# Second-layer experts: halves of weights, inputs and gated activations as 16-bit floats instead of rounded 32-bit words

## The chip, the cores and the metric

The kernel runs on the eight NeuronCores of one Trainium2 chip, every core with the same program. The metric is the device time of one execution in microseconds (us), that of the slowest core. Engines are called as in the profile: PE is TensorE (matmul), PEld its weight loads, DVE is VectorE, ACT is ScalarE, POOL is GpSimd, SP is SyncE, which here only issues DMAs.

## What is computed

Two transformer layers over 128 sequences of 64 tokens of width 128, in 32-bit floats. Each layer adds a gated cross-attention and then a gated mixture of experts to the running `x`. The change lies in the second layer's experts, of which this is the core:

```python
combine = jnp.zeros((T, E), xf.dtype).at[jnp.arange(T)[:, None], topk_idx].add(tw)   # 6 of 32 experts a token
def expert_step(acc, inp):
    gu, dn, c = inp
    g = xf @ gu[:I].T
    u = xf @ gu[I:].T
    o = jax.nn.silu(g) * u @ dn.T
    return (acc + c[:, None] * o, None)
routed, _ = jax.lax.scan(expert_step, jnp.zeros_like(xf), (experts_gate_up, experts_down, combine.T))
sh = jax.nn.silu(xf @ shared_gate_w.T) * (xf @ shared_up_w.T)
shared_out = sh @ shared_down_w.T
```

`xf` is the layer-normed input, 32 experts have an inner width of 64, and a shared expert has 128. All experts are computed for all tokens and weighted by `combine`.

## The kernel before

**Stages.** Every core computes the first layer's attention for all 8192 tokens (`attention`, because the first layer's routing needs all scores), then the first layer's experts for its own 1024 tokens (`first_ffn`), the second layer's attention weights (`delay_weights`), and then `second_layer` for its 1024 tokens, which stand as two groups of 512 columns.

**Split products.** To get 32-bit accuracy out of fast matmuls, an operand is kept as a high half and a low half: ACT copies the value into the narrower type (high), and POOL or DVE subtracts that from the value (low). A product is then three matmuls: high by high, low weight by high input, high weight by low input. The first layer holds its halves as 16-bit floats (F16: `x16`, `WH`, `WL`, `XH`, `XL`, `HH`, `HL`). The second layer's experts hold theirs as rounded 32-bit words (F32R): the weights `WFH` and `WFL`, the normed input `e_XH` and `e_XL`, and the gated activations `f_hh` and `f_hl`, in three places of a ring each.

**Weights.** `WFH` and `WFL` hold 17 expert pairs (the 16 pairs of the 32 experts and the shared expert) of 384 columns each: 128 for gate, 128 for up, 128 for down. They are loaded and split two pairs at a time during the first layer's attention: ACT writes `WFH` (line 429), POOL writes `WFL` (line 491), nine instructions each, in among the attention's own work.

**The expert loop.** It goes over N2 = 34 pairs (17 for each of the two column groups). For pair n:

- PE `up(n)` (line 1388): three matmuls for the gate bank, three for the up bank, 128x512 each.
- ACT `silu(n)` (line 1453), then DVE `gate(n)` multiplies by the up bank into `f_au` (line 1609; the first nine on POOL, line 1501, while DVE does the routing).
- POOL `weight(n)` multiplies by the routing weights `CB` into `f_ac` (line 1512). `CB` comes from DRAM by DMA. The shared expert has no weight. POOL may be nine products ahead of `low`.
- ACT `high(n)` copies into `f_hh` (line 1461), DVE `low(n)` subtracts into `f_hl` (line 1613).
- PE `down(n)` (line 1399): three matmuls that accumulate into the output bank of the group.

The order on each engine is written out by hand. PE runs 14 `up`s ahead, then `up(n+14)` and `down(n)` in turn, and when the `up`s have run out, 14 `down`s alone. ACT alternates `high(n)` and `silu(n+14)`; DVE alternates `gate(n+12)` and `low(n)`. `high(n)` waits until `down(n-3)` has freed its place in the ring. So a chain can close on itself: down, gate matmuls of the next up, silu, high, low, and down again.

Of the kernel before, what the change touches and what calls it, by code (L numbers as in the profile page):

```python
# [4 lines left out]

F32 = mybir.dt.float32
F32R = mybir.dt.float32r
F16 = mybir.dt.float16
BF16 = mybir.dt.bfloat16
I32 = mybir.dt.int32  # L10
# [7 lines left out]
TG = 512  # L18
# [21 lines left out]
PAIRS = E1 // 2 + 1  # L40
# [5 lines left out]
TO = T // CORES  # L46
# [23 lines left out]
def need(eng, sem, n):  # L70

    if n <= START:
        return
    eng.wait_ge(sem, n)
# [7 lines left out]
def group(i):  # L82

    return bass.ds(i * TG, TG)


def has(j):

    return 0 <= j < G
# [7 lines left out]

def attention(nc, sem, P, W, xg, cg, X, SC, STATS, WR, WH, WL, WFH, WFL, ins, scratch):


    with ExitStack() as ctx:
# [39 lines left out]
        chunks = [slice(k, min(k + CHUNK1, PAIRS)) for k in range(0, PAIRS, CHUNK1)]  # L141
# [8 lines left out]
        def steps(body):  # L150
            for i in range(-4, G + 2):
                for t in range(TPG):
                    body(i, t, TPG * i + t)

        def tile(n):
            return 0 <= n < TILES

        def raw(k):
            pairs = chunks[k]
            return WR[:, k % 2, 0:(pairs.stop - pairs.start) * 3 * 128].rearrange("p (k c) -> p k c", c=3 * 128)  # L160
# [187 lines left out]
        def _(act):  # L348
# [68 lines left out]
            def body(i, t, n):  # L417
# [9 lines left out]
                if t == 0 and 0 <= k < len(chunks):  # L427
                    act.wait_ge(raw_loaded[k % 2], 16 * (k // 2 + 1))
                    nc.scalar.activation(WFH[:, chunks[k]], raw(k), ACT.Copy).then_inc(wf_hi, 1)
                q = i - FIRST - 2  # L430
# [23 lines left out]
        @block.gpsimd  # L454
        def _(pool):
            def x_low(j):
                pool.wait_ge(x_hi, j + 1)
                nc.gpsimd.tensor_tensor(x16[:, j % XRING, 1], xg[:, j % 2, :], x16[:, j % XRING, 0],  # L458
                                        ALU.subtract).then_inc(x_lo, 1)

            def c_low(j):
                pool.wait_ge(c_hi, j + 1)
                nc.gpsimd.tensor_tensor(c16[:, j % 2, 1], cg[:, j % 2, :], c16[:, j % 2, 0],
                                        ALU.subtract).then_inc(c_lo, 1)

            def halves(n):
                e = ES[:, n % ERING]
                pool.wait_ge(exped, n + 1)
                need(pool, summed, n - ZRING + 1)
                nc.gpsimd.tensor_tensor(zh[:, n % ZRING], e[:, :, 0:L // 2], e[:, :, L // 2:L], ALU.add).then_inc(halved, 1)  # L470

            def scale_v(n):
                b, j, t = n % 2, n // TPG, n % TPG
                pool.wait_ge(v_out, 2 * j + 2)
                pool.wait_ge(inverted, n + 1)
                need(pool, pv_done, n - 1)
                if n == 0:
                    pool.wait_ge(zeroed, 3)
                nc.gpsimd.tensor_tensor(VV[:, b, :, :, 0:3:2].rearrange("p u q g e d -> p (u q) g (e d)"),  # L479
                                        v32[:, j % VRING, 2 * t:2 * t + 2].rearrange(  # L480
                                            "p b (q g) e d -> p (b q) g (e d)", g=2),
                                        rz[:, b].rearrange("p (q g) -> p q g", g=2).unsqueeze(3).to_broadcast(
                                            [128, HB, 2, 2 * DH]), ALU.mult).then_inc(v_scaled, 1)

            def body(i, t, n):
                if t == 2 and has(i + 3):
                    x_low(i + 3)
                k = i - 1
                if t == 1 and 0 <= k < len(chunks):
                    pool.wait_ge(wf_hi, k + 1)  # L490
                    nc.gpsimd.tensor_tensor(WFL[:, chunks[k]], raw(k), WFH[:, chunks[k]].bitcast(F32),
                                            ALU.subtract).then_inc(wf_lo, 1)
                q = i - FIRST - 2
                if t == 1 and 0 <= q < 2:
                    pool.wait_ge(w_hi, q + 1)
                    nc.gpsimd.tensor_tensor(WL[:, q], WR[:, q, 0:WC0], WH[:, q],
                                            ALU.subtract).then_inc(w_lo, 1)
                if tile(n - 1):
                    scale_v(n - 1)
                if t == 0 and has(i + 2):  # L500
                    c_low(i + 2)
                if tile(n + 1):
                    halves(n + 1)

            steps(body)
# [729 lines left out]

def second_layer(nc, sem, P, W, X, S, WFH, WFL, ins, we_dram, c_dram, out):


    with ExitStack() as ctx:
        def sb(name, shape, dt):  # L1240
            return ctx.enter_context(nc.sbuf_tensor(name, shape, dt))
# [3 lines left out]
        RA, RC, RH = LEAD + 3, 9, 3  # L1245
        CQ, RB = 2, 6
        NC = (PAIRS - 1) // CQ
        N2 = GO * PAIRS
        XH, XL = sb("e_XH", [128, TO], F32R), sb("e_XL", [128, TO], F32R)
        ag = sb("ag", [128, GO, TG], F32)  # L1250
        sq = sb("e_sq", [128, GO, TG], F32)
        xn = sb("e_xn", [128, GO, TG], F32)
# [7 lines left out]
        uc = sb("f_up", [128, 2, TG], F32)  # L1260
        au = sb("f_au", [128, RA, TG], F32)
        ac = sb("f_ac", [128, RC, TG], F32)
        hh = sb("f_hh", [128, RH, TG], F32R)
        hl = sb("f_hl", [128, RH, TG], F32R)
        o32 = sb("f_out", [128, GO, TG], F32)

        loaded = [sem("e_loaded0"), sem("e_loaded1")]
# [18 lines left out]
        def pair(n):  # L1286
            return n // PAIRS, n % PAIRS
# [5 lines left out]
        def product(n):  # L1293

            return au[:, n % RA, :] if pair(n)[1] == PAIRS - 1 else ac[:, n % RC, :]

        def need_gated(eng, n):

            if n >= EARLY:
                eng.wait_ge(gated, n - EARLY + 1)  # L1300
            elif n >= 0:
                eng.wait_ge(gated_early, n + 1)
# [31 lines left out]
        def _(pe):  # L1334
# [38 lines left out]
            def up(n):  # L1373
# [7 lines left out]
                for bank, col, done in ((BG[s], 0, g_done), (BU[s], 128, u_done)):  # L1381
                    if done is u_done:
                        if n < EARLY + 2:
                            need(pe, u_copied, n - 1)
                        else:
                            pe.wait_ge(gated, n - 1 - EARLY)
                    for m, (w, x) in enumerate(((WFH, XH), (WFL, XH), (WFH, XL))):
                        last = nc.tensor.matmul(bank, w[:, k, col:col + 128], x[:, group(b)],  # L1388
# [3 lines left out]
            def down(n):  # L1392
# [4 lines left out]
                pe.wait_ge(lo, n + 1)  # L1397
                for m, (w, h) in enumerate(((WFH, hh), (WFL, hh), (WFH, hl))):
                    last = nc.tensor.matmul(BY[b], w[:, k, 256:384], h[:, s, :],  # L1399
# [90 lines left out]
        @block.gpsimd  # L1490
        def _(pool):
            def low(j):
                pool.wait_ge(x_hi, j + 1)
                nc.gpsimd.tensor_tensor(XL[:, group(j)], xn[:, j, :], XH[:, group(j)].bitcast(F32),
                                        ALU.subtract).then_inc(x_lo, 1)

            def gate(n):
                s = n % 2
                pool.wait_ge(silu_done, n + 1)
                pool.wait_ge(u_copied, n + 1)  # L1500
                nc.gpsimd.tensor_tensor(au[:, n % RA, :], sg[:, s, :], uc[:, s, :], ALU.mult).then_inc(gated_early, 1)  # L1501

            def weight(n):
                b, k = pair(n)
                if k == PAIRS - 1:
                    return
                m = NC * b + k // CQ
                if k % CQ == 0:
                    pool.wait_ge(c_loaded[m % RB], 32 * (m // RB + 1))
                need_gated(pool, n)  # L1510
                need(pool, lo, n - RC + 1)
                nc.gpsimd.tensor_tensor(ac[:, n % RC, :], au[:, n % RA, :], CB[:, m % RB, k % CQ, :],  # L1512
                                        ALU.mult).then_inc(weighted, 1)

            for j in range(GO):
                low(j)
            for n in range(EARLY):
                gate(n)
            for n in range(N2):
                weight(n)  # L1520

        @block.vector
        def _(dve):
# [86 lines left out]

            def low(n):
                dve.wait_ge(hi, n + 1)
                nc.vector.tensor_tensor(hl[:, n % RH, :], product(n), hh[:, n % RH, :].bitcast(F32),  # L1613
                                        ALU.subtract).then_inc(lo, 1)

            def result(b):
# [7 lines left out]
            n = alternate(0, choose_groups)  # L1624
# [149 lines left out]
def program(nc, ins, out):  # L1774
    with ExitStack() as ctx:
# [4 lines left out]
        def sb(name, shape, dt):  # L1780
            return ctx.enter_context(nc.sbuf_tensor(name, shape, dt))
# [9 lines left out]
            "centre16": [128, 128], "w16h": [128, 3 * 128], "w16l": [128, 3 * 128], "xi": [128, XC], "gl": [128, E0],  # L1791
            "one_rows": [128, 128], "bias_rows": [128, XC], "v_rows": [128, 128], "woh": [128, XC], "wol": [128, XC]}.items()}
        X = sb("X", [128, TO], F32)
        WFH = sb("WFH", [128, PAIRS, 3 * 128], F32R)
        WFL = sb("WFL", [128, PAIRS, 3 * 128], F32R)
        V = {n: sb("v_" + n, [128, 128], F32) for n in ("wq1T", "wk1T", "L1_xattn_Wv", "wo1T")}
        V |= {n: sb("v_" + n, [NBO, 128], F32) for n in ("L1_xattn_bq", "L1_xattn_bk")}
        V |= {n: sb("v_" + n, [128, 1], F32) for n in ("L1_xattn_bv", "L1_xattn_bo")}
# [3 lines left out]
        with ExitStack() as first_layer:  # L1802
# [8 lines left out]
            with ExitStack() as early:  # L1811
                xg = early.enter_context(nc.sbuf_tensor("xg", [128, 2, TG], F32))
                cg = early.enter_context(nc.sbuf_tensor("cg", [128, 2, TG], F32))
                shared_constants(nc, sem, P, W, xg, cg, ins)
                attention(nc, sem, P, W, xg, cg, X, SC, STATS, WR, WH, WL, WFH, WFL, ins, scratch.ap())
            XH, XL = of_first("XH", [128, TO], F16), of_first("XL", [128, TO], F16)
# [71 lines left out]
```

## Time and profile before

| | us |
|---|---|
| median of three runs | 553.87 |
| the three runs | 553.87, 552.78, 556.92 |
| the profiled execution | 555.17 |
| its slowest core (core 4), first to last instruction | 553.4 |
| its fastest core (core 0) | 538.7 |

Busy time on the slowest core: PE 454.1 us (82% of the span), DVE 390.5 (71%), POOL 341.0 (62%), ACT 343.7 (62%). The first layer's attention runs until about 250 us, its experts from about 280 to 415, the second layer's routing and first `up`s from about 430 to 485, and the expert loop with its `down`s from there to the end.

PE is called busy from a matmul's start to its modelled end, and ends overlap with the next start. The rate of matmuls is therefore read from the spacing of their starts or from a chain of them, not from the duration of one. PEclk is the share of TensorE's full clock that was granted. In the chain of waits, "issue" is time in which an engine waited for nothing that the profile shows.

### The profile page before, as it was taken

What the parts mean: (1) busy time and instruction counts of PE and PEld (TensorE: products, weight loads), DVE (VectorE), ACT (ScalarE), POOL (GpSimd) and SP (SyncE); (2) the same over time, 40 slices, a digit from 0 to 9 for tenths busy, and PEclk for the clock granted to TensorE, in tenths of its full rate; (3) what the DMA queues carried; (4) which work ended last, traced back from release to release, by engine and by line L of the source; (5) the groups of instructions that cost most, each with busy time, mean ns of one, the idle gap of its engine ahead of it and who ended that gap; (6) DMA issues with size and microseconds to landing.
All of it is one profiled execution on the core that took longest, in us unless ns stands there. A gap on an engine that the chain in (4) does not pass through costs nothing. (4 is left out here: it accounts for less than half of the span.)

```text
span 553.4 us, 15004 instructions; the slowest of 8 cores (538.7 to 553.4 us)
## 1 busy us (share of the span) xinstructions
PE 454.1 (82%) x5876; PEld 293.7 (53%) x5876; DVE 390.5 (71%) x854; ACT 343.7 (62%) x631; POOL 341.0 (62%) x314
## 2 busy tenths in 40 slices
PE   1558999999989889977688989975993778899986
PEld 1223555555555545544345757643671366578864
DVE  5736999888889768886479887886234149357776
ACT  3346788877878667753497989854752336254453
POOL 2115888888878667864177878779630027078871
PEclk9977999999999989998799999986886657688888
DMA  4266665555565664320002111100001000399940
GB/s 110 76 166 197 161 169 163 169 164 158 154 142 148 172 167 122 97 61 2 24 8 71 40 39 40 40 0 1 1 11 31 20 1 1 54 146 173 146 119 19
DMA packets 39526, 49.60 MB, mean 90 GB/s; under 512 B 6184, under 2 KB 28512, under 8 KB 39456
## 3 DMA queue, kind: packets, MB, share of 16 engines
q1 hardware_dynamic: 32544, 42.35, 30.4%
q10 hardware_dynamic: 6912, 6.29, 4.8%
q8 instruction: 47, 0.77, 0.6%
q14 instruction: 23, 0.19, 0.1%
HBM read 39.57 MB, written 9.05 MB: 88 GB/s over the span
## 5 line engine op out<-in xcount | busy, mean ns | idle before, releaser
L895 POOL TENSOR_TENSOR HL<-HS,HH 128x1024 f16<-128x1024 f32 x36 | 85.9, 2387 | 25.7 <-ACT HH L858 24.2
L531 DVE TENSOR_REDUCE mx<-P 128x16 bf16<-128x1024 f32 x64 | 77.4, 1209 | 24.4 <-PE P L268 22.3
L470 POOL TENSOR_TENSOR zh<-ES 128x512 f32<-128x512 f32 x64 | 82.1, 1283 | 10.2 <-ACT ES L405 10.1
L405 ACT ACTIVATE ES<-P 128x1024 f32<-128x1024 f32 x64 | 65.5, 1024 | 9.8 <-PE P L278 9.6
L1512 POOL TENSOR_TENSOR f_ac<-f_au,CB 128x512 f32<-128x512 f32 x32 | 46.6, 1478 | 24.6 <-DMA CB<-c_dram 21.9
L748 PE MATMUL P<-WH,HH 128*128 128x128 f16 x288 | 52.6, 226 | 6.9 <-POOL HL L895 6.2
L856 ACT ACTIVATE HS<-P,WR 128x512 f32<-128x512 f32 x72 | 51.3, 712 | 7.1 <-PE P L732 6.9
L479 POOL TENSOR_TENSOR VV<-v,rz 128x256 f32<-128x256 f32 x64 | 39.7, 621 | 23.7 <-DVE rz L543 21.0
L748 PE MATMUL P<-WH,HL 128*128 128x128 f16 x288 | 52.7, 227 | 0.0
L748 PE MATMUL P<-WL,HH 128*128 128x128 f16 x288 | 52.7, 226 | 0.0
L858 ACT ACTIVATE HH<-P,WR 128x512 f16<-128x512 f32 x72 | 51.7, 718 | 0.0
L268 PE MATMUL P<-QM,KS 96*64 96x256 f16 x512 | 42.5, 289 | 9.9 <-DMA QM<-qk_scratch 5.1
L458 POOL TENSOR_TENSOR x<-xg,x 128x512 f16<-128x512 f32 x16 | 18.6, 1162 | 50.2 <-ACT x L352 48.6
L415 ACT ACTIVATE OH<-P 128x128 f16<-128x128 f32 x64 | 17.5, 274 | 48.7 <-PE P L294 41.9
L278 PE MATMUL P<-mx,w_minus 128*128 128x512 bf16 x128 | 40.4, 399 | 6.6 <-DVE mx L531 6.2
L294 PE MATMUL P<-ES,VV 128*32 128x64 f32 x2048 | 43.2, 225 | 1.1 <-issue 1.0
L1613 DVE TENSOR_TENSOR f_hl<-f_ac,f_hh 128x512 fp32r<-128x512 f32 x32 | 31.6, 1001 | 16.5 <-ACT f_hh L1461 16.3
L537 DVE TENSOR_REDUCE zz<-zh 128x16 f32<-128x512 f32 x64 | 42.9, 670 | 0.0
L268 PEld LDWEIGHTS P<-QM,KS 96*64 96x64 f16 x512 | 24.3, 113 | 33.4 <-issue 22.0
L1453 ACT ACTIVATE f_silu<-P 128x512 f32<-128x512 f32 x34 | 20.3, 598 | 34.2 <-PE P L1388 30.7
L294 PEld LDWEIGHTS P<-ES,VV 128*32 128x32 f32 x2048 | 32.5, 111 | 8.8 <-issue 2.0
L748 PEld LDWEIGHTS P<-WH,HH 128*128 128x128 f16 x288 | 30.0, 104 | 9.7 <-issue 7.8
(332 smaller groups left out, 1374.1 us busy)
## 6 DMA issues: line engine op xcount, KB each, us to landing
qk_scratch<-qk SPq DMA_DIRECT2D x32, 256.0 KB, 4.0
CB<-c_dram SPq DMA_DIRECT2D x32, 256.0 KB, 12.1
QM<-qk_scratch SPq DMA_DIRECT2D x192, 32.0 KB
KS<-qk_scratch ACTq DMA_DIRECT2D x48, 128.0 KB
WR<-in_experts SPq DMA_DIRECT2D x9, 514.5 KB, 4.1
xg<-in_xT SPq DMA_DIRECT2D x16, 256.0 KB, 4.5
cg<-in_ctxT SPq DMA_DIRECT2D x16, 256.0 KB, 4.7
WR<-in_experts SPq DMA_DIRECT2D x8, 384.0 KB, 4.0
```

Of the source, the lines that this page charges most:

```text
L268: last = nc.tensor.matmul(S[n % 2][64 * hh:64 * hh + 64, u, 256 * half:256 * half + 256], KS[:, p, g, c0:c0 + 64], QM[:, p, g, :, c0:c0 + 64],
L278: last = nc.tensor.matmul(S[n % 2][:, u, :].rearrange("p (h l) -> p h l", l=L), W["minus"][:], mx[:, n % 2, HB * u:HB * u + HB].unsqueeze( ...
L294: last = nc.tensor.matmul(BO[b][32 * jq:32 * jq + 32, L * u:L * u + L], VV[:, b, u, jq, hg:hg + 2].rearrange("p g e d -> p (g e d)"), ES[: ...
L405: nc.scalar.activation(ES[:, n % ERING], s, ACT.Exp, scale=DH ** -0.5 / WSCALE ** 2).then_inc(exped, 1)
L470: nc.gpsimd.tensor_tensor(zh[:, n % ZRING], e[:, :, 0:L // 2], e[:, :, L // 2:L], ALU.add).then_inc(halved, 1)
L531: nc.vector.tensor_reduce(mx[:, n % 2], S[n % 2].rearrange("p u (h l) -> p (u h) l", l=L), AX.X, ALU.max).then_inc(maxed, 1)
L537: nc.vector.tensor_reduce(zz[:, b], zh[:, n % ZRING], AX.X, ALU.add).then_inc(summed, 1)
L748: last = nc.tensor.matmul(BY[u][:, cols], h[:, u, c, cols], a[:, w, wc], start=(c == 0 and j == 0 and k == 0), stop=(c == FC - 1 and k == ...
L856: nc.scalar.activation(HS[:, u, c, :], P[:, c, :], ACT.Gelu_apprx_tanh, bias=bias).then_inc(gelu_done, 1)
L858: nc.scalar.activation(HH[:, u, c, :], P[:, c, :], ACT.Gelu_apprx_tanh, bias=bias).then_inc(act_hi, 1)
L895: nc.gpsimd.tensor_tensor(HL[:, n % 2, hs], HS[:, n % 2, hs], HH[:, n % 2, hs], ALU.subtract).then_inc(low_done, 1)
L1512: nc.gpsimd.tensor_tensor(ac[:, n % RC, :], au[:, n % RA, :], CB[:, m % RB, k % CQ, :], ALU.mult).then_inc(weighted, 1)
```

## The change

Six buffers change their element type from F32R to F16: `WFH`, `WFL`, `e_XH`, `e_XL`, `f_hh`, `f_hl`. The three subtractions read the high half as it is, without reading it as a 32-bit word. No instruction is added, removed or moved on any engine, and all shapes stay; the constant `F32R` goes, so that every line below it has a number lower by one. The six buffers need half the memory.

```diff
-F32R = mybir.dt.float32r
@@ attention, POOL
-                    nc.gpsimd.tensor_tensor(WFL[:, chunks[k]], raw(k), WFH[:, chunks[k]].bitcast(F32),
+                    nc.gpsimd.tensor_tensor(WFL[:, chunks[k]], raw(k), WFH[:, chunks[k]],
                                             ALU.subtract).then_inc(wf_lo, 1)
@@ second_layer
-        XH, XL = sb("e_XH", [128, TO], F32R), sb("e_XL", [128, TO], F32R)
+        XH, XL = sb("e_XH", [128, TO], F16), sb("e_XL", [128, TO], F16)
...
-        hh = sb("f_hh", [128, RH, TG], F32R)
-        hl = sb("f_hl", [128, RH, TG], F32R)
+        hh = sb("f_hh", [128, RH, TG], F16)
+        hl = sb("f_hl", [128, RH, TG], F16)
@@ second_layer, POOL
-                nc.gpsimd.tensor_tensor(XL[:, group(j)], xn[:, j, :], XH[:, group(j)].bitcast(F32),
+                nc.gpsimd.tensor_tensor(XL[:, group(j)], xn[:, j, :], XH[:, group(j)],
                                         ALU.subtract).then_inc(x_lo, 1)
@@ second_layer, DVE
-                nc.vector.tensor_tensor(hl[:, n % RH, :], product(n), hh[:, n % RH, :].bitcast(F32),
+                nc.vector.tensor_tensor(hl[:, n % RH, :], product(n), hh[:, n % RH, :],
                                         ALU.subtract).then_inc(lo, 1)
@@ program
-        WFH = sb("WFH", [128, PAIRS, 3 * 128], F32R)
-        WFL = sb("WFL", [128, PAIRS, 3 * 128], F32R)
+        WFH = sb("WFH", [128, PAIRS, 3 * 128], F16)
+        WFL = sb("WFL", [128, PAIRS, 3 * 128], F16)
```

## Rows read from the trace of the kernel before

**Rows 1.** Spans of the cores: us from first to last instruction, mean granted TensorE clock.

```profile
core 1: 550.7 us, clock 0.934
```

**Rows 2.** Stretches, core 4, then core 1: us, PE, PEld, DVE, ACT, POOL busy; PEclk.

```profile
500.00:510.00 10.00, 10.00 (x40) 8.32 (x39) 6.89 (x9) 4.88 (x9) 8.09 (x6) 0.81 0.98 191
...
500.00:510.00 10.00, 9.57 (x40) 7.15 (x40) 8.79 (x10) 4.46 (x8) 10.00 (x7) 1.00 0.87 209
```

**Rows 3.** Chain of waits in order of time, core 4: start us, us, what.

```profile
500.83 1.57 PE P L1388 x6
```

**Rows 4.** The same chain on core 1, a turn of the loop, and the end.

```profile
499.75 0.96 PE P L1399 x3
500.71 0.71 PE P L1388 x3
...
501.46 0.47 issue
501.94 0.63 ACT f_hh L1461
502.59 1.77 DVE f_hl L1613
...
519.35 1.39 PE P L1388 x6
...
533.63 6.44 DVE f_hl L1613 x5
...
541.84 0.70 DVE f_hl L1613
...
545.07 2.39 PE P L1399 x9
```

**Rows 5.** PE in order of time, cores 0, 4 and 1: start us, us, instruction.

```profile
280.92 0.38 PE L732 MATMUL P<-XH,WH 128*128 128x512 f16 x1 [0.35 <-ACT HH L858]
281.14 0.38 PE L732 MATMUL P<-XH,WL 128*128 128x512 f16 x1
281.35 0.38 PE L732 MATMUL P<-XL,WH 128*128 128x512 f16 x1
...
386.18 0.44 PE L732 MATMUL P<-XH,WL 128*128 128x512 f16 x1
386.44 0.44 PE L732 MATMUL P<-XL,WH 128*128 128x512 f16 x1
...
499.75 0.50 PE L1399 MATMUL P<-f_hh,WFH 128*128 128x512 f32 x1 [0.22 <-DVE f_hl L1613]
500.08 0.39 PE L1399 MATMUL P<-f_hh,WFL 128*128 128x512 f32 x1
```

**Rows 6.** POOL in order of time on core 1, three looks that overlap.

```profile
499.10 3.46 POOL L1512 TENSOR_TENSOR f_ac<-f_au,CB 128x512 f32<-128x512 f32 x2
500.81 3.00 POOL L1512 TENSOR_TENSOR f_ac<-f_au,CB 128x512 f32<-128x512 f32 x2
502.51 3.00 POOL L1512 TENSOR_TENSOR f_ac<-f_au,CB 128x512 f32<-128x512 f32 x2
```

**Rows 7.** Single lines, core 4: count, ns min/median/max, first and last start, forms.

```profile
L352 ACT ACTIVATE x<-xg x16: 613/621/630, 11.3 to 218.1; 128x512 f16<-128x512 f32 x16
L1742 DVE TENSOR_TENSOR w_w16l<-w,w_w16h x1: 557/557/557, 5.8 to 5.8; 128x384 f16<-128x384 f32 x1
L458 POOL TENSOR_TENSOR x<-xg,x x16: 1151/1158/1203, 12.0 to 218.8; 128x512 f16<-128x512 f32 x16
L491 POOL TENSOR_TENSOR WFL<-WR,WFH x9: 993/1822/1841, 61.5 to 169.0; 128x768 fp32r<-128x768 f32 x8, 128x384 fp32r<-128x384 f32 x1
```

**Rows 8.** Waits on core 1 (us, times, longest), and its products on POOL.

```profile
POOL VV L479 <- DVE rz L543: 22.1, 26, 3.4
POOL f_ac L1512 <- DVE f_hl L1613: 6.4, 9, 0.8
L1512 POOL TENSOR_TENSOR f_ac<-f_au,CB x32: 1263/1304/1752, 485.3 to 537.8; 128x512 f32<-128x512 f32 x32
```

## The prediction

> **What bounds the kernel now.** The spans and granted clocks of the cores come first. The profiled execution took 555.17 us, 1.3 us over the median of the three runs (553.87) and inside their spread (552.78 to 556.92). Its slowest core, core 4, has a span of 553.4 us, so 1.8 us lie around the span; core 1 has 550.7 [rows 1]. Next, the table of stretches: in the middle of the second layer's experts core 4's TensorE had a granted clock of 0.81 of full speed and was busy all the time, while core 1 had 1.00 and was not [rows 2]. So two pictures must be costed, and whichever core is last counts.
>
> The chain of waits of core 4 shows the first picture. From 488 to 532 us it is only TensorE, six up matmuls in 1.57 us and three down ones for each expert pair, over and over: 0.262 us a matmul, 2.36 for the nine of a pair [rows 3].
>
> The chain of core 1 shows the second. There a step of two pairs goes round in a ring: three down matmuls 0.96, three gate matmuls of the up step 0.71, ScalarE's silu 0.47 (the chain calls it issue), its copy to `hh` 0.63, VectorE's `hl` 1.77, and back to the down matmuls: the `hl` that began at 502.59 ends at 504.36, some 4.65 us after the downs of 499.75, so 2.33 a pair [rows 4]. `hl` alone need not take 1.77: it is held up by GpSimd. The rows in order of time show how [rows 6]. GpSimd's `f_ac` products stand back to back, starting at 499.10, 500.81 and 502.51, 1.70 apart while an `hl` runs in between; the two that begin at 500.81 take 3.00 together, so the undisturbed one 1.30. An `hl` that arrives in the middle of a product waits for its end and then delays the next product by 0.4. The `hl` of 502.59 came 0.08 us after a product had begun at 502.51, and waited out nearly all of it. After 519 us the ring is no longer the limit on core 1: TensorE alone, 1.39 for six up matmuls, 0.232 each [rows 4]. Then the ups run out and a tail of 14 downs follows.
>
> **The change part by part.** No instruction is added, removed or moved; the element type of `WFH`, `WFL`, `XH`, `XL`, `hh` and `hl` changes.
>
> *ScalarE writes* (`WFH` 9 times in the attention, `hh` 34 times): 0 us. The 32-bit `hh` takes 0.63 [rows 4]; the first layer's `x16`, same 128x512 source, 16-bit result, takes 0.621 [rows 7].
>
> *VectorE's `hl`* (34): one operand stays 32-bit, the other and the result become 16-bit. The nearest row with exactly these types is the constants' `w16l`, 384 columns in 557 ns [rows 7]. An estimate for 512 lies between 557 and 743 (557 x 512/384); a 32-bit `hl` with GpSimd out of the way takes 0.70 in the tail [rows 4]. I take 0.70, inside those bounds, so no change; only two or three such `hl`s are on the path, which bounds it at -0.4 to +0.1 us. What matters more is whether a 16-bit second operand still stands in GpSimd's way. The rows cannot show it for this pair of operations. One end is that it does not: then the ring loses 1.1 us of its 4.65 (1.77 less 0.70). I take that it does, since the number of columns is the same. The Trainium skill, "SBUF — State Buffer", Who interferes with whom, says that a VectorE instruction with two SBUF inputs takes its second input through the read port it shares with GpSimd and that one holds it while the other waits. The waits of the 32-bit `hl`s above agree with it.
>
> *GpSimd's low halves* (`WFL` 9, `XL` 2): a 768-column `WFL` takes 1.82 [rows 7]; 16-bit low halves take 1.158 for 512 columns [rows 7], that is at most 1.74 for 768 by plain scaling. Some 8 x 0.1 = 0.8 us of GpSimd time in the attention. There GpSimd idles 22.1 us waiting for VectorE's `rz` alone [rows 8], so that idle time hides it, and if that cover were gone it would be worth 0.8. I take 0. The two `XL`s lie under TensorE's routing and variance matmuls: 0.
>
> *TensorE's matmuls* (306 of 128x512): the only term on the path. At clock 1.00 the 32-bit ones start every 0.232 us [rows 4]; the first layer's 16-bit ones, same shape, start at 280.92, 281.14, 281.35, 0.215 apart [rows 5]. So 0.017 each. At clock 0.81 the 16-bit ones start 0.26 apart [rows 5], the same as the 32-bit 0.262 [rows 3]: 0. After a stall the 32-bit second matmul starts 0.33 behind the first (499.75 to 500.08), 0.10 more than in a stream; the 16-bit one 0.22 [rows 5], nothing more. So up to 0.10 at each stall. Here a rule speaks against the gain: the Trainium skill, "TensorE: Matmul & The Clock Gate", Back-to-back issue gap, gives the gap by columns alone (216 ns for 512 warm); by it the sum would be 0. The 16-bit rows agree, the 32-bit ones (0.232) do not, and the rows are used.
>
> Now the sum on core 1. TensorE-bound stretch from 519 to 531: six pairs at 9 x 0.017 = 0.15, together 0.9. Tail: some 15 matmuls on the path (the last nine, 2.39 [rows 4], and three before each of two stalls) 0.26, three stalls at 0.05 (half the bound) 0.15: 0.4. Ring: six matmuls and a stall are 0.15 to 0.20 less, which is more than the 0.08 by which `hl` missed the product's start. So `hl` would come in ahead and not wait 1.2 us. But that does not bring 1.2 us a turn. GpSimd has 32 products; if each has an `hl` inside it takes 32 x 1.70 = 54.4 us, and from 485.3 to the last one's end (537.8 + 1.3) it already took 53.8, 6.4 of it idle behind `hl`, since it may be nine products ahead at the most [rows 8]. So what the ring gains, GpSimd's products and the five `hl`s contending with them in the tail (6.44 us [rows 4]) give back. The bounds for the ring are 0 and 3.2 (half of the idle 6.4 us); I use 0.3, by the end that the GpSimd count is nearest to. Sum on core 1: -0.9 - 0.4 - 0.3 = -1.6. On core 4, at 0.81: TensorE-bound throughout, -0 to -0.3. The end is set now by one kind of core, now by the other; midway I take -0.9 from the median: **553.0 us**. By the profiled execution's own time that is 555.17 - 0.9 = 554.3.
>
> **Rivals.** (a) *Nothing to be measured:* the last core is one at 0.81, where 16-bit matmuls start no closer. For it: core 4 was last, and 16-bit matmuls of the first layer had 0.81 too [rows 5]. Time 553.9. (b) *The ring opens for good:* 16-bit `hl` no longer meets GpSimd, or arrives early each time, and GpSimd keeps up. Then 13 pairs go from 2.33 to 9 x 0.215 = 1.94: 5.1, and with 0.9 and 0.4 it is -6.4: 547.5. Half of it is 550.3. Against it: the 54.4 us of GpSimd. (c) *Slower:* `hl` lands one product later. Place: the ring on core 1; the price is one more undisturbed product, 1.30 us a turn, seven turns: +9.1, 563.0. It decides if the ring gets longer by more than the slack ahead of the next product, some 1.2 us, or if the faster TensorE shifts arrivals so that each pair's `hl` meets a just-begun product. For it: an `hl` that came 0.08 late lost 1.2 us; against it: the ring gets shorter. (d) *The clock:* a core now at 1.00 falls to 0.81 because TensorE is denser: core 1 becomes core 4, +2.7 (553.4 - 550.7), 556.6; or the reverse, 551.2. Nothing in the rows says which.
>
> **How the numbers follow.** Forecast (-0.3 to -2) 0.50; (a) 0.17; (b) in full 0.08 and in half 0.08; (c) 0.06; (d) 0.11 both ways. About 1% (5.5 us) is what a measurement of this kernel tells from no change: faster is (b) in full, 0.08; slower is (c), 0.06 and 0.01 for a fall of the clock on top; the rest, 0.85, is the same. The range from 549.8 (the ring's 3.2 on top of 0.9) to 556.6 (the price of the lower clock) leaves out (b) in full, (c), and a little on either side.
>
> **What would show it.** After the change L1387 and L1398 should start 0.215 apart where the clock is 1.00, and 0.262 at 0.81. The 16-bit `hh` should stay at 0.62, `hl` in the tail at 0.70, and `hl` under GpSimd should still reach 1.2 to 1.8. GpSimd's last product should end about as long after its first as now, 54 us. Attention and the first layer should not move. The prediction is wrong if 16-bit `hl` no longer waits, if GpSimd's products get shorter, or if the matmuls start no closer at full clock.

## The result and the profile after

| | before | after |
|---|---|---|
| median of the executions compared, us (14 each) | 554.18 | 551.28 |
| ratio after/before, 95% interval | | 0.9942 (0.9915 to 0.997) |
| profiled execution, us; longest span | 555.17; 553.4 (core 4) | 550.57; 548.9 (core 4) |

The measured 551.28 lies between the forecast of 553.0 and the lower bound of its range, 549.8. The interval is 1.7 to 4.7 us less time, under 1%. The changed lines stand one line higher than before (L1387 is L1388 of before, L1398 is L1399, and so on).

First the spans, then core 4 and core 1 in the stretch of [rows 2] (columns as there).

```profile
core 1: 548.8 us, clock 0.913
...
core 4: 548.9 us, clock 0.916
```

```profile
500.00:510.00 10.00, 9.64 (x44) 4.03 (x42) 7.98 (x9) 5.38 (x11) 10.00 (x8) 1.00 0.95 218
```

```profile
500.00:510.00 10.00, 9.38 (x44) 3.95 (x42) 8.91 (x10) 5.03 (x10) 10.00 (x7) 1.00 1.06 231
```

In this execution no core had the lower clock in the experts, where before cores 4 to 7 had 0.81. So the two profiles are compared on cores at 1.00 only, by the length of the stage that the change can touch: from the start of GpSimd's first weighted product to the start of VectorE's last `f_out`. "At 1.00" (2.4 GHz) stands for a core without 0.81. After the change four of these cores also had 3 to 4 us at 0.50 (1.2 GHz) in the stage, right after TensorE had stood still for 2.0 to 2.1 us: cores 4 and 6 at 488, cores 1 and 3 in the tail. On core 1 the ends of the stage are the first start of the first row and the last start of the second, in the view of single lines (count, ns min/median/max, first and last start); the first such row of before is in [rows 8], its second stands here first.

```profile
L1618 DVE SCALAR_TENSOR_TENSOR f_out<-P,w_gf,X x2: 745/748/751, 532.3 to 547.5; 128x512 f32<-128x512 f32 x2
```

```profile
L1511 POOL TENSOR_TENSOR f_ac<-f_au,CB x32: 1254/1712/1759, 485.7 to 536.5; 128x512 f32<-128x512 f32 x32
...
L1617 DVE SCALAR_TENSOR_TENSOR f_out<-P,w_gf,X x2: 746/748/751, 530.1 to 545.6; 128x512 f32<-128x512 f32 x2
```

So 62.2 us (485.3 to 547.5) became 59.9 (485.7 to 545.6). Over the cores at 1.00 it was 62.7 in the mean before (cores 0 to 3: 62.2 to 63.1) and 60.4 after (all eight: 59.6 to 61.5; the four without a stretch at 0.50 alone: 60.3): **2.3 us less**. Up to the start of the last up matmul it is 2.7 less (46.0 to 43.3), and in the tail behind it 0.4 more (16.7 to 17.1; from core to core 0.1 less to 1.4 more).

The chain of waits on core 1, answering to [rows 4]: one turn of the ring, and the tail.

```profile
499.90 1.67 DVE f_hl L1612
...
501.61 0.82 PE P L1398 x3
502.44 1.29 PE P L1387 x6
503.73 0.65 PE P L1398 x3
504.38 0.66 PE P L1387 x3
...
505.09 0.47 issue
505.56 0.63 ACT f_hh L1460
...
506.21 1.67 DVE f_hl L1612
...
531.46 7.28 DVE f_hl L1612 x5
...
540.37 0.70 DVE f_hl L1612
...
543.45 2.13 PE P L1398 x9
```

A turn is now 6.31 us (499.90 to 506.21) and handles three pairs, 2.10 a pair; before it was 4.65 for two, 2.33. The ring lasts until 526.81; the stretch that TensorE alone bounded before, after 519, is gone.

Why three pairs: VectorE and GpSimd in order of time in the next turn (start us, us, instruction). VectorE first.

```profile
506.21 1.66 DVE L1612 TENSOR_TENSOR f_hl<-f_ac,f_hh 128x512 f16<-128x512 f32 x1 [0.66 <-ACT f_hh L1460]
...
508.39 1.16 DVE L1612 TENSOR_TENSOR f_hl<-f_ac,f_hh 128x512 f16<-128x512 f32 x1
...
510.58 0.69 DVE L1612 TENSOR_TENSOR f_hl<-f_ac,f_hh 128x512 f16<-128x512 f32 x1 [0.44 <-ACT f_hh L1460]
```

Then GpSimd, looks that overlap as in [rows 6].

```profile
506.06 2.94 POOL L1511 TENSOR_TENSOR f_ac<-f_au,CB 128x512 f32<-128x512 f32 x2
```

```profile
508.96 3.45 POOL L1511 TENSOR_TENSOR f_ac<-f_au,CB 128x512 f32<-128x512 f32 x2
```

The `hl` of 506.21 began 0.15 after a product (506.06) and waited for it, 1.66. The next began late in a product: 1.16. The third began at 510.58, ahead of the product after the one of 508.96, which starts at about 510.65 (the two together end at 512.41, and a delayed product takes 1.75): it did not wait, 0.69. In [rows 4, 6] the `hl` in that place, at 502.59, came 0.08 too late and took 1.77. This is the step that opens the ring.

TensorE after a stall and in a stream:

```profile
507.93 0.39 PE L1398 MATMUL P<-f_hh,WFH 128*128 128x512 f16 x1 [0.31 <-DVE f_hl L1612]
508.15 0.38 PE L1398 MATMUL P<-f_hh,WFL 128*128 128x512 f16 x1
508.37 0.38 PE L1398 MATMUL P<-f_hl,WFH 128*128 128x512 f16 x1
508.58 0.38 PE L1387 MATMUL P<-e_XH,WFH 128*128 128x512 f16 x1
```

Starts are 0.21 to 0.22 apart, the first gap after the stall too (0.33 in [rows 5]). And GpSimd's waits on core 1 (us, times, longest), answering to [rows 8]:

```profile
POOL VV L478 <- DVE rz L542: 25.9, 30, 3.1
...
POOL f_ac L1511 <- DMA CB<-c_dram: 17.9, 3, 15.4
...
POOL f_ac L1511 <- DVE f_hl L1612: 0.7, 1, 0.7
```

GpSimd waited 6.4 us for `hl`s before, and 0.7 now. (Of the 17.9, 15.4 lie ahead of its first product.)

### The profile page after: what moved, and what is told of

Its sections match the earlier page's. It is cut to its first block and busy times, and to the rows that moved or that the text cites. A ratio compares the mean times of both kernels' runs of the same rounds, so it can differ in the third digit from the quotient of the medians.

```text
span 548.9 us, 15004 instructions; the slowest of 8 cores (536.9 to 548.9 us)
## 1 busy us (share of the span) xinstructions
PE 440.7 (80%) x5876; PEld 253.5 (46%) x5876; DVE 393.5 (72%) x854; ACT 342.6 (62%) x631; POOL 339.8 (62%) x314
## 5 line engine op out<-in xcount | busy, mean ns | idle before, releaser
L747 PE MATMUL P<-WH,HH 128*128 128x128 f16 x288 | 51.2, 223 | 6.9 <-POOL HL L894 6.0
L478 POOL TENSOR_TENSOR VV<-v,rz 128x256 f32<-128x256 f32 x64 | 39.7, 620 | 25.9 <-DVE rz L542 23.1
L747 PE MATMUL P<-WL,HH 128*128 128x128 f16 x288 | 51.2, 223 | 0.0
L747 PE MATMUL P<-WH,HL 128*128 128x128 f16 x288 | 51.2, 223 | 0.0
L414 ACT ACTIVATE OH<-P 128x128 f16<-128x128 f32 x64 | 17.5, 274 | 52.2 <-PE P L293 47.3
L1612 DVE TENSOR_TENSOR f_hl<-f_ac,f_hh 128x512 f16<-128x512 f32 x32 | 35.4, 1124 | 11.6 <-ACT f_hh L1460 11.6
```

The source lines that it names most:

```text
L747: last = nc.tensor.matmul(BY[u][:, cols], h[:, u, c, cols], a[:, w, wc], start=(c == 0 and j == 0 and k == 0), stop=(c == FC - 1 and k == ...
```

## The experiments

Each ran beside the kernel before on the same chip. The times of the slowest of eight cores scatter by several us, so each kernel is judged by the stage as defined above, over the cores that had clock 1.00 in it. That is one profiled execution of each kernel, so two other measures are given too: the times, and the mean length of all core spans with a mean clock of 0.912 or more, over all executions. Theory R says that the ring's timing decides; rivals S, D and C and the other letters are explained in the expectations.

**1. Only the up half, only the down half.** `WFH` and `WFL` were split into a tensor for gate and up and one for down (which adds 9 instructions each on ScalarE and GpSimd in the attention), so that the types can differ.

```diff
-        WFH = sb("WFH", [128, PAIRS, 3 * 128], F32R)
+        WFH = (sb("WFH", [128, PAIRS, 2 * 128], F16), sb("WDH", [128, PAIRS, 128], F32R))   # up16
+        WFH = (sb("WFH", [128, PAIRS, 2 * 128], F32R), sb("WDH", [128, PAIRS, 128], F16))   # down16
```

Expected of up16:

> Only the gate and up weights and the inputs XH, XL are 16-bit; the down weights, hh and hl stay 32-bit. Measure: the stage from GpSimd's first weighted product to VectorE's last result, at granted clock 1.00; before 62.2 to 63.1 us (mean 62.7), after 59.6 to 61.5 (mean 60.4). Theory R (the ring's timing: what counts is whether the chain downs, gates, silu, hh, hl gets shorter by more than 0.08 us, so that hl comes in ahead of GpSimd's next product): of that chain only three gate matmuls get shorter, 0.05 us, less than 0.08, so the ring stays at two pairs in about 4.6 us; only the TensorE-bound pairs at the end gain, 6 x 0.10 = 0.6. Stage 62.0, time 0.7 us under before. Rival S (each 16-bit matmul saves its 0.017 and more, wherever it stands): six of nine matmuls are 16-bit, so two thirds of the 2.3: stage 61.2, time 2 us under before. Rival D (a 16-bit hl is what no longer meets GpSimd): hl is 32-bit here, so nothing: 62.7.

Expected of down16:

> Only the down weights, hh and hl are 16-bit; the gate and up weights and XH, XL stay 32-bit. Same stage as for up16. Theory R: in the ring's chain the three down matmuls after the stall go from 0.96 to 0.82, 0.14 us, more than 0.08: the ring opens to three pairs a turn, as after, with the six ups still at 1.39: a turn of 6.4 to 6.5, 2.15 a pair. Stage 60.9 to 61.3, time 1.5 to 2 us under before, most of the change's gain from a third of its matmuls. Rival S: one third of the 2.3: stage 61.9, time 0.8 us under. Rival D: all of it, 60.4, with hl shorter than 1.67 where it meets a product.

Measured: up16's stage 62.1 (cores 2 to 7: 61.7 to 62.6), down16's 60.8 (cores 0 to 5: 60.1 to 61.3). Six of nine matmuls bring 0.6 us, the other three bring 1.9: theory R, and rival S falls. The spans of all executions, uncertain by about 1 us, point the same way: 545.89 before, 545.27 in up16 (0.6 less), 543.80 in down16 (2.1 less). Rival D (a 16-bit `hl` that no longer meets GpSimd) falls by the `hl`s themselves: 1.60 and 1.82 in down16, 1.66 in the changed kernel. Chain of waits of up16, core 3:

```profile
497.04 1.75 DVE f_hl L1616
...
498.83 0.97 PE P L1402 x3
499.81 0.68 PE P L1391 x3
...
501.65 1.75 DVE f_hl L1616
```

The ring is the old one, two pairs in 4.61 (497.04 to 501.65), with downs at 0.97. Of down16, core 0:

```profile
482.47 1.82 DVE f_hl L1616
...
484.34 0.82 PE P L1402 x3
...
489.10 1.60 DVE f_hl L1616
...
490.74 0.82 PE P L1402 x3
```

Downs at 0.82, a turn of 6.40 (484.34 to 490.74) as in the changed kernel. What counts is the 0.14 by which three downs after a stall got shorter. The times don't show the stages: 1.0003 (0.9957 to 1.0049) of before for down16, 1.0078 (1.0023 to 1.0134) for up16. Up16's executions had lower clocks (0.905 in the mean over all core spans, 0.910 for the kernel before beside it); why is not settled.

**2. The ring's timing without the types, and the types without the timing.** early_before is the kernel before with the two ScalarE steps of the ring over 384 columns, from the thirteenth pair on (it leaves out the other 128 columns of these two steps); late_after and late2_after are the changed kernel with one or two dummy instructions ahead of `hh`.

```diff
-                nc.scalar.activation(sg[:, s, :], BG[s], ACT.Silu).then_inc(silu_done, 1)
+                cols = slice(0, TG if n < LEAD else 384)                          # early_before; hh likewise
+                nc.scalar.activation(sg[:, s, cols], BG[s][:, cols], ACT.Silu).then_inc(silu_done, 1)
...
+                nc.scalar.activation(late[:, n:n + 1], W["eps"][:], ACT.Copy)     # late_after; twice in late2_after
                 nc.scalar.activation(hh[:, n % RH, :], product(n), ACT.Copy).then_inc(hi, 1)
```

Expected of early_before:

> The kernel before, all 32-bit, with the silu and the copy to hh of every pair from the thirteenth on over 384 of the 512 columns (the last 128 columns keep old values, that part of the computation is left out). This shortens the ring's chain on ScalarE by about 0.1 for each of the two instructions and changes nothing on TensorE, VectorE and GpSimd. Theory R: 0.2 is more than 0.08, so the ring opens as in the changed kernel though no type is changed: three pairs in about 6.4 us, 2.13 a pair. Stage 60.3 to 60.9, time about 2 us under before. Rival S and rival D (the gain is the matmuls' own time, or the 16-bit hl's): stage within 0.4 of 62.7; at most the chain's own 0.2 a turn, 0.1 a pair, 1.3 us in all: 61.4.

Expected of late_after:

> The changed kernel with one more ScalarE instruction, 128x1, ahead of each copy to hh (its result is read by nobody); it makes hh some 0.2 us later and leaves every type as in the changed kernel. Theory R: the chain is as long again as before the change, hl arrives just after a product's start, and the ring falls back to two pairs in about 4.6 us (2.3 a pair) until TensorE bounds at 2.0 a pair. Stage 62.3 to 63, time 2 to 2.5 us over the changed kernel, so about that of before. Rival S: 0.2 once a turn of three pairs, 12 x 0.07 = 0.9: stage 61.2. Rival D: the same 61.2 or less, with short hl.

Expected of late2_after:

> The changed kernel with two dummy ScalarE instructions, 128x1, ahead of each copy to hh. One of them made hh 0.10 us later (late_after: 0.20 + 0.53 in place of 0.63), two make it about 0.30 later, so the ring's chain is 0.1 longer than before the change. Theory R (timing): no turn of three pairs is left, every turn is two pairs with an hl of 1.7 to 1.8: 2.3 a pair, the stage at clock 1.00 is 62.3 to 63.5 us, as before the change or worse, though every type is 16-bit. Rival S (each delay simply adds): 0.2 more per turn of two or three pairs than late_after's 61.7, about 8 turns: 63.3 at most, but with turns of three pairs still there.

Measured: early_before 61.4 (eight cores, 60.9 to 62.0), late_after 61.7 (cores 0, 1, 6, 7: 60.9 to 62.6), late2_after 62.2 (cores 2 to 5: 61.9 to 62.6); times 1.0004 (0.995 to 1.0058), 1.0 (0.9953 to 1.0047) and 0.9981 (0.9935 to 1.0027) of before. The delays came out smaller than expected, since neighbouring ScalarE instructions overlap: the copy still takes 0.62, but starts 0.10 ahead of the dummy's end, and the chain shows the remaining 0.53. So the delay is 0.10 with one (0.20 + 0.53 for 0.63), 0.19 with two. Chain of late2_after, core 3:

```profile
504.09 1.71 DVE f_hl L1615
...
505.85 0.82 PE P L1399 x3
506.67 0.66 PE P L1388 x3
...
507.84 0.19 ACT f_late L1461
508.04 0.09 ACT f_late L1462
508.13 0.53 ACT f_hh L1463
...
508.68 1.71 DVE f_hl L1615
```

With 16-bit types throughout, this turn is again two pairs in 4.59 (504.09 to 508.68). Here theory R said that no turn of three pairs would be left; two longer ones stand at the start of the loop (486.35 to 501.25, seven pairs). On late_after's core 1 turns of two and three pairs are mixed. So in the profiled executions the stage goes 60.4, 61.7, 62.2 as the chain gets 0, 0.10 and 0.19 longer, and 0.19 is just what the change took off it (downs 0.96 to 0.82, gates 0.71 to 0.66). **By these profiles 1.8 of the 2.3 us come from the ring's timing, the other 0.5 from all else.** A delay that merely added to turns of three pairs would cost 0.06 a pair; the ten pairs from 501.25 to 524.30 took 2.30 each instead of 2.10, so there it was the rhythm. The share, however, rests on one execution of each kernel, and the spans of all executions do not show it: they are 543.77 in late_after (545.89 before beside it), 543.59 in late2_after (545.80), and 543.48 in the changed kernel in experiment 3. By them the dummies cost 0.1 to 0.3 us, uncertain by about 1. How often the other executions fell into the turn of two pairs is not known, so the 1.8 is not shown beyond these profiles. The other way round, early_before, whose types are the old ones, core 1:

```profile
503.42 0.87 PE P L1399 x3
504.29 1.40 PE P L1388 x6
505.69 0.70 PE P L1399 x3
506.39 1.39 PE P L1388 x6
```

From 488.45 to 523.47 its chain is TensorE alone, 2.09 to 2.27 a pair: the ring opened, but the 32-bit matmuls bound at 2.09, so it gained 1.3, not the 2 expected. The stage of 61.4 alone would fit rival S as well, which allowed 1.3 for a chain that is 0.2 shorter; it is the chain that decides, as no ring is left in it. Over all executions its spans are 544.28, 1.6 less than before (545.89).

**3. The clock.** The two kernels unchanged, on one chip, with the clock of every core in twelve executions each.

Expected of ctrl:

> The kernel before once more, on the same chip as the changed one, with the span and mean granted clock of every core in each execution. Theory R: the stage from the first weighted product to the last result takes 62.2 to 63.1 us on cores at clock 1.00 in it and 65.3 to 66.7 at 0.81; one or two pairs of cores in three executions of four have 0.81 there. Rival C (the clock: the change gains because the 32-bit matmuls draw the lower clock more often): here over 25% of the cores' spans have a mean clock under 0.90, against under 5% in the changed kernel.

Expected of after2:

> The changed kernel once more. Theory R: stage 59.6 to 61.5 us at clock 1.00, 64 to 65.5 at 0.81; as many cores at the lower clock as in the kernel before on the same chip, give or take a third; cores of equal mean clock 2 to 2.5 us shorter than before; time 2 to 3 us under. Rival C: the same stage, but hardly a core under 0.90, and at equal mean clock a difference of under 1 us.

Measured: times 1.0007 (0.9962 to 1.0053) and 0.9938 (0.9904 to 0.9973) of before. In both kernels 22 of 96 core spans have a mean clock under 0.90, so rival C falls as a cause of the gain in this experiment. (In the 14 executions of the result none of the changed kernel's 112 spans is under 0.90; for the kernel before only the profiled one has its clocks on record, with two of eight. So a part of the 2.9 us there may be the clock's.) Spans with a clock of 0.912 or more are 2.0 us shorter in the changed kernel (545.45 in the mean of 53, 543.48 of 52). In the profiles the stage at 1.00 was 62.2 and 63.0 against 60.5 to 61.3; at 0.81 it was 65.9 in the mean of ten cores (with those of the first profile; 65.1 to 68.0) against 64.9 of four (64.0 to 65.6). Two of these four had 1.00 from 540 on; on the two that stayed at 0.81 it was 64.9 too, and the tail 16.7, against 17.1 before. The difference is inside the spread of the ten cores.

**4. Without GpSimd's two-input products.** The weighting by `CB` was replaced by one with a constant (so the routing weights are left out of the result).

```diff
-                nc.gpsimd.tensor_tensor(ac[:, n % RC, :], au[:, n % RA, :], CB[:, m % RB, k % CQ, :],
-                                        ALU.mult).then_inc(weighted, 1)
+                nc.gpsimd.tensor_scalar(ac[:, n % RC, :], au[:, n % RA, :], 0.125, None, ALU.mult).then_inc(weighted, 1)
```

Expected of light_before:

> The kernel before with GpSimd's weighting product (two inputs, f_au times CB) replaced by a product with a constant (one input; the routing weights are left out of the result). Theory R (GpSimd's two-input products, of which an hl in their middle waits for the end, hold the ring at two pairs a turn): no hl takes over 0.8 us, the ring is gone, TensorE alone bounds at 2.09 a pair, and the five hl of the tail take 0.7 each. Up to the last up matmul 20 x 0.24 = 4.8 us less, tail 5 to 6 us less: stage 52 to 54. Rival G (GpSimd's own time, not its lock, is the bound): hl still 1.1 in the mean, stage over 58.

Expected of light_after:

> The changed kernel with the same product with a constant. Theory R: TensorE-bound at 9 x 0.215 = 1.94 a pair: 20 x 0.15 = 3 us less than light_before up to the last up matmul, and 0.3 to 0.6 in the tail; stage 48.5 to 50.5, 3 to 3.6 us under light_before: more than the 2.3 that the change gave with the lock in place. Rival G: 2.3 or less.

light_before had 0.81 on all eight cores (stage 62.7 to 64.0, TensorE busy throughout), so it could not be compared, and was run once more. Expected of light_before2:

> light_before once more (the routing weights are left out of the result), for its clock: in its first profile all eight cores had a granted clock of 0.81 in the experts, where light_after, 16-bit and without pauses, had 1.00 on all eight. Theory C (32-bit matmuls without pauses get the lower clock, 16-bit ones do not): again 0.81 on all eight cores, stage 62.7 to 64. Theory N (pairs of cores fall to 0.81 in some executions, whatever the types): some pairs at 1.00, and there the up matmuls run at 2.09 a pair without the ring's pauses: up to the last up matmul 42 to 43 us (45.5 to 46.4 in the kernel before at 1.00).

Measured: light_before2 had 1.00 on all cores, so theory C of this run falls. In both the long waits of `hl` are gone (1.17 at the most) and TensorE runs at 2.09 and 1.94 a pair: up to the last up matmul 42.5 to 43.7 us against 39.7 to 40.3, the 3 us expected. But the stage is 57.6 in light_before2 and 59.2 in light_after, longer with the 16-bit types, where theory R expected 3 less; this too is one execution of each. Times 0.987 (0.9814 to 0.9927) and 0.9892 (0.9851 to 0.9933) of before for light_before and light_after; their spans are 541.80 and 541.06, so over all executions the 16-bit kernel is not the longer one. GpSimd's products in light_after, then in light_before2, core 1:

```profile
505.24 3.91 POOL L1511 TENSOR_SCALAR f_ac<-f_au 128x512 f32<-128x512 f32 x2
```

```profile
507.18 3.92 POOL L1511 TENSOR_SCALAR f_ac<-f_au 128x512 f32<-128x512 f32 x2
```

```profile
506.14 3.37 POOL L1512 TENSOR_SCALAR f_ac<-f_au 128x512 f32<-128x512 f32 x2
```

```profile
510.95 2.94 POOL L1512 TENSOR_SCALAR f_ac<-f_au 128x512 f32<-128x512 f32 x2
```

In light_after every product of the loop takes 1.97 (they start 1.94 apart, the pace of the pairs, and an `hl` begins 0.07 ahead of each); in light_before2 most take 1.48 and one in four 1.92. Faster matmuls brought the `hl`s into step with the products, and the end is then GpSimd's: 32 products from 484.0 to 540.3.

**5. Is GpSimd the next bound?** In the changed kernel its 32 products fill 49.2 of the 52.4 us between the first's start and the last's end on core 1. Some of them were given to VectorE: eight in share8, six in share6.

```diff
+        MOVED = (1, 5, 9, 13, 18, 22, 26, 30)                     # share6: (1, 12, 22, 25, 28, 31)
...
+                nc.vector.tensor_tensor(au[:, n % RA, :], au[:, n % RA, :], CB[:, m % RB, k % CQ, :],
+                                        ALU.mult).then_inc(shared, 1)
```

Expected of share8:

> The changed kernel with 8 of GpSimd's 32 weighting products (pairs 1, 5, 9, 13 of each half) done by VectorE, in place in f_au; nothing left out. Theory P (since the change GpSimd is the bound of the stage: on core 1 its 32 products of 1.57 us fill 50.2 of the 52.4 us from the first to the last, and it waits for an hl only 0.7): 8 products less are 12.6 us less of GpSimd's time, given back in part because VectorE's product also holds the port (8 x 0.4) and VectorE gets 8 x 0.7 to 1.2 more; TensorE bounds next, at 1.94 to 2.1 a pair. Stage 57 to 59 (60.4 in the changed kernel), time 1.5 to 3 us under it. Rival V (VectorE, busy most of the stage, is as near the bound): its 8 more instructions of about 1.2 add 9.6: stage 61 to 66, slower than the changed kernel.

Expected of share6:

> As share8, but with only 6 products moved (pairs 1 and 12 of the first half, 5, 8, 11 and 14 of the second), most of them where VectorE has no gates left to do. Theory P: 6 x 1.57 = 9.4 us less of GpSimd's time, VectorE's 4 of them in the tail cost 0.7 each once GpSimd has ended: stage 57.5 to 59, time 1 to 3 us under the changed kernel. Rival V: 60 to 62.

Measured: share8's stage 60.3 (cores 0 to 3, 6, 7: 59.4 to 61.0), no gain, and theory P's price missed; share6's profile had 0.81 on every core for most of the stage, which took 66.5 in the mean, against 64.9 in after2 at that clock: no gain there either. Times 0.9943 (0.9882 to 1.0005) and 0.9944 (0.9898 to 0.999) of before, as the changed kernel's 0.9938. GpSimd's waits in share8 from 484 on:

```profile
POOL f_ac L1516 <- DMA CB<-c_dram: 24.0, 7, 17.5
POOL f_ac L1516 <- DVE f_hl L1627: 9.5, 8, 2.3
```

GpSimd now waits: 6.5 us for the routing weights `CB` behind its first product (24.0 less 17.5; 2.5 in the changed kernel) and 9.5 for `hl`s (0.7). On core 1 the chain goes through GpSimd's products and waits between them until 510.92, and from 514.90 to 528.08 through TensorE alone, at 1.94 a pair. So GpSimd was not the only limit: behind it stand the transfers of `CB` and then TensorE. No version that beats the changed kernel was found.

## Why the prediction was right and wrong

The time, 2.9 us under before by the medians, lies in the range and in the case "within 1%"; the size was forecast at 0.9, and on a core at full clock at 1.6 against 2.3 measured. Two errors partly cancelled in that: the ring and the stretch behind it gave 1.5 more than forecast, the tail 0.8 less. Step by step:

- *Matmuls at 1.00 and 0.81:* right. 0.215 to 0.22 apart at 1.00, 0.263 at 0.81 in after2. The Trainium skill, "TensorE: Matmul & The Clock Gate", Back-to-back issue gap, gives the isolated gap by columns alone, about 216 ns for 512. The 16-bit rows of this stream agree with that figure and the 32-bit ones (0.232) do not, so the sum of 0 that follows from it was not what happened.
- *The stall:* the bound was right and the value too low. Three downs went from 0.96 to 0.82: 0.05 from the stream, 0.09 from the stall, where half of 0.10 was put into the tail.
- *ScalarE's `hh` and VectorE's `hl`:* right. 0.62 in the median; 0.68 to 0.70 undisturbed; under GpSimd 1.16 to 1.75 on core 1. The rival that a 16-bit `hl` gets out of GpSimd's way is refuted. The rule of the Trainium skill, "SBUF — State Buffer", Who interferes with whom, that the two engines hold each other up at a shared port, held for the new types (1.66 at 506.21).
- *GpSimd's low halves:* 1.64 instead of 1.82 for 768 columns, 1.5 us in nine, about twice the estimate; hidden as argued, beside 25.9 us of waits for `rz`.
- *The ring:* the mechanism was right, the size wrong, and this is **the term that failed**. "0.15 to 0.20 less, which is more than the 0.08" is what happened: 0.19 shorter, and the `hl` 0.07 ahead of the product instead of 0.08 behind. But 0.3 us were booked for it, "by the end that the GpSimd count is nearest to". That count took 1.70 for each product with an `hl` inside it and so found GpSimd full. The prediction's own figures spoke against it: 53.8 us less 6.4 idle are 47.4 for the 32 products of the kernel before, which met as many `hl`s. The chain goes round in turns, though, in which one product in four is undisturbed (1.26; the other three 1.71 to 1.76), so 32 products took 50.1 us, not 54.4, and the 6.4 us that GpSimd had waited for `hl`s were free to use: 0.7 was left. The span of its products fell from 54.2 to 52.4 on core 1, where it was said to stay at 54.
- *The TensorE-bound stretch,* -0.9: did not come as a term of its own. The ring with three pairs a turn runs at 2.10 a pair, the pace at which TensorE had run there (2.09). The two terms together were forecast at -1.2 and are -2.7, of which late2_after's profile puts about 1.8 down to the ring's rhythm.
- *The tail,* -0.4: wrong in sign in the mean, +0.4. On core 1 the last nine matmuls got their 0.26 (2.39 to 2.13), but the five `hl`s contending with GpSimd took 7.28 instead of 6.44. That such `hl`s would "give back" was said, and booked under the ring.
- *The core at 0.81,* 0 to -0.3: it measured about -1.0, from few cores and inside their spread, so no difference is shown there. Weighing it half pulled the forecast from -1.6 to -0.9. Which pairs of cores have 0.81 changes from one execution to the next in both kernels, so rival (d) has no base in the types.
- *Rival (c),* an `hl` one product later: did not come in the changed kernel; late2_after's profile shows its kind, 0.19 us for 1.8.

## What to carry to other kernels

Where engines go round in a ring and one must wait out a whole instruction of another, a few hundredths of a microsecond decide between two rhythms: compare what a change takes off the ring's chain with the margin by which the wait is met or missed, then write out the new turn with its numbers of steps and of disturbed and undisturbed instructions, before booking it as given back. A total such as "each product disturbed" is an upper bound on the busy time; the rhythm decides how much of it is paid. Judge effects of a few us by the stage on cores at equal granted clock, since the slowest of eight cores scatters by more, and then look whether the spans of all executions at such a clock agree, since a rhythm seen in one execution need not be that of all.

## What the runs showed of the hardware that was not expected

- GpSimd's product with a constant (one input) takes longer than that with two: 1.48 against 1.26, undisturbed. An `hl` that begins 0.7 us inside it costs neither of them anything (1.48 and 0.69, light_before2, core 1, 504.69 and 505.39); one that begins 0.07 ahead of its start makes it 1.97 (light_after).
- Contention can lock in step: in light_after's profile, with faster matmuls, every product of the loop met an `hl` the same way, and the stage was 1.6 us longer than in light_before2's with the slower ones.
- Neighbouring ScalarE instructions overlap by 0.10, so a dummy of 0.20 delays the copy behind it by 0.10 only.
